# Two-layer graph network: edge features split ahead, b2 by ScalarE, scatter windows of 32

## The edit

The 64-wide edge features are split while the first layer runs: ScalarE and GpSimd make both parts on half-blocks that stand on 128 partitions, and the parts are stored to a DRAM tensor `eparts`, from which the gated layer loads them stacked (high on partitions 0 to 63, low on 64 to 127). The weights are then the stacked side's partner: the high weights twice, and the low weights twice. b2 no longer enters by a product with ones; ScalarE copies it into the two banks ahead of the W2 product, which adds to what is there. In the gated layer VectorE makes the remainder and the third part of a whole block in one instruction each, GpSimd's share of the third part is gone, and the gate's sum is one instruction over two PSUM banks. TensorE makes the gate's product ahead of the transposes. The scatter window is 32 nodes wide, not 64, in both layers. The buffers of the loop are allocated in another order, on multiples of 128 bytes.

```diff
-WIN = 64
+WIN = 32
...
+        eparts = nc.dram_tensor("eparts", [2, DE, TILES * P], F32, kind="Internal").ap()
...
-        bank = [ctx.enter_context(nc.psum_tensor(f"bank{i}", [P, 512], F32)) for i in range(8)]
+        low_banks = [ctx.enter_context(nc.psum_tensor(f"bank{i}", [P, 512], F32)) for i in range(2)]
+        u_banks = ctx.enter_context(nc.psum_tensor("u_banks", [P, 1024], F32))
+        high_banks = [ctx.enter_context(nc.psum_tensor(f"bank{i}", [P, 512], F32)) for i in range(4, 8)]
+        bank = low_banks + [u_banks[:, 0:512], u_banks[:, 512:1024]] + high_banks
...  SyncE
+            def load_attr(b, half, q):
+                if at_least(b, 2):
+                    sp.wait_ge(e_lo, b - 1)
+                w = tiles_of(b) * P // 2
+                for h in range(2):
+                    sp.dma_start(er[h * DE:(h + 1) * DE, q, 0:w], eaT[:, bass.ds(b * BLK + h * w, w)]).then_inc(e_loaded[q], 16)
+            def store_attr(b, half, q):
+                sp.wait_ge(e_lo, b + 1)
+                w = tiles_of(b) * P // 2
+                for h in range(2):
+                    sp.dma_start(eparts[:, :, bass.ds(b * BLK + h * w, w)].rearrange("n f e -> f n e"),
+                                 ex[h * DE:(h + 1) * DE, q, :, 0:w].bitcast(F32)).then_inc(e_stored[q], 16)
+            def step0(b, half, q):
+                if inside(b):
+                    load0(b, half, q)
+                if inside(b - 2):
+                    load_attr(b - 2, half - 1, q)
+                if inside(b - 4):
+                    store_attr(b - 4, half - 2, q)
             def load1(b, half, q):
                 if at_least(b, 2):
-                    sp.wait_ge(L[1]["lo_done"], b - 1)
+                    sp.wait_ge(L[1]["u_mm"], 2 * (b - 1))
+                    sp.wait_ge(L[1]["h_mm"], KD * (b - 1))
...
-                sp.dma_start(raw[0:DE, q, 0, 0:tiles_of(b) * P], eaT[:, bass.ds(b * BLK, tiles_of(b) * P)]).then_inc(loaded[1][q], 16)
-                sp.dma_start(raw[DE:P, q, 0, 0:tiles_of(b) * P], eaT[:, bass.ds(b * BLK, tiles_of(b) * P)]).then_inc(loaded[1][q], 16)
+                e = tiles_of(b) * P
+                sp.dma_start(xh[:, q, 0, 0:e].bitcast(F32), eparts.rearrange("n f e -> (n f) e")[:, bass.ds(b * BLK, e)]).then_inc(loaded[1][q], 16)
...  GpSimd
+            def attr_lo(b, q):
+                pool.wait_ge(e_hi, b + 1)
+                w = tiles_of(b) * P // 2
+                nc.gpsimd.tensor_tensor(ex[:, q, 1, 0:w], er[:, q, 0:w], ex[:, q, 0, 0:w].bitcast(F32),
+                                        ALU.subtract).then_inc(e_lo, 1)
             def step0(b, half, q):
                 gather(0, b, xtab, D)
                 if not isinstance(b, int) or b + 2 < NBLK:
-                    lo(0, b + 2, q, KD)
+                    lo(b + 2, q)
+                attr_lo(b, q)
...
-            def step1(b, half, q):
-                if not isinstance(b, int) or b + 1 < NBLK:
-                    gather(1, b + 1, ptab, 2 * D)
-                if inside(b - 2):
-                    part2_last(b - 2, q)
-                if not isinstance(b, int) or b + 1 < NBLK:
-                    lo(1, b + 1, 1 - q, 1)
...
-            for b in range(NBLK + 2):
-                step1(b, b // 2, b % 2)
+            for b in range(1, NBLK):
+                gather(1, b, ptab, 2 * D)
...  ScalarE
+            def attr_hi(b, half, q):
+                act.wait_ge(e_loaded[q], 32 * (half + 1))
+                if at_least(b, 2):
+                    act.wait_ge(e_stored[q], 32 * half)
+                w = tiles_of(b) * P // 2
+                nc.scalar.activation(ex[:, q, 0, 0:w], er[:, q, 0:w], ACT.Copy).then_inc(e_hi, 1)
...  first layer's step
-                    hi(0, b + 2, half + 1, q, KD)
+                    hi(b + 2, half + 1, q)
+                if inside(b):
+                    attr_hi(b, half, q)
...  gated layer
+            def seed(b, c):
+                if at_least(b, 1):
+                    act.wait_ge(L[1]["m_done"], 2 * (b - 1) + c + 1)
+                elif c == 0:
+                    act.wait_ge(opened, 1)
+                    act.wait_ge(s_b2, 32)
+                nc.scalar.activation(bank[4 + c][:, :].rearrange("p (t d) -> p t d", t=2), b2b[:, :, :], ACT.Copy).then_inc(L[1]["seeded"], 1)
             def step1(b, half, q):
-                if inside(b):
-                    rh(b, q, 0)
-                if inside(b):
-                    rh(b, q, 1)
-                if not isinstance(b, int) or b + 1 < NBLK:
-                    hi(1, b + 1, half + (q == 1), 1 - q, 1)
-                if inside(b - 1):
-                    gates(b - 1, 1 - q)
+                if not at_least(b, 1):
+                    seed(b, 0)
+                    seed(b, 1)
+                rh(b, q, 0)
+                rh(b, q, 1)
+                gates(b, q)
+                if at_least(b, 1):
+                    for c in range(pairs_of(b)):
+                        seed(b, c)
...  TensorE
-                    for n, v in enumerate((xh, xl)):
-                        mm = nc.tensor.matmul(bank[k][:, 0:e], wp[:, k * P:(k + 1) * P], v[:, q, 0, 0:e],
-                                              start=False, stop=(n == 1), skip_group_check=True)
+                    nc.tensor.matmul(bank[k][:, 0:e], wp_hi[:, k * P:(k + 1) * P], xh[:, q, 0, 0:e],
+                                     start=False, stop=False, skip_group_check=True)
+                    mm = nc.tensor.matmul(bank[k][:, 0:e], wp[:, k * P:(k + 1) * P], xh[:, q, 0, 0:e],
+                                          start=False, stop=True, skip_group_check=True)
...  c_tile
-                if t % 2 == 0 and at_least(b, 1):
-                    pe.wait_ge(L[1]["m_done"], 2 * (b - 1) + c + 1)
-                passes = [(ones_r[:, :], b2r[:, :])]
-                passes += [(v[:, q, k, t * P:(t + 1) * P], w2[w][:, k, :]) for k in range(KD) for v, w in ((hh, 0), (hh, 1), (hl, 0))]
+                if t % 2 == 0:
+                    pe.wait_ge(L[1]["seeded"], 2 * b + c + 1)
+                passes = [(v[:, q, k, t * P:(t + 1) * P], w2[w][:, k, :]) for k in range(KD) for v, w in ((hh, 0), (hh, 1), (hl, 0))]
...  gated layer's step
-                    if not at_least(b, 1):
-                        u_mm(b, q)
+                    if inside(b):
+                        u_mm(b, half, q)
                         th_mm(b, half, q)
-                    elif inside(b):
-                        th_mm(b, half, q)
-                        u_mm(b, q)
...  VectorE
+            def rest1(b, q):
+                dve.wait_ge(L[1]["m_done"], 2 * b + pairs_of(b))
+                m = mf[:, q, 0:tiles_of(b), :]
+                nc.vector.tensor_tensor(rf[:, q, 0:tiles_of(b), :], m, upper(m), ALU.subtract).then_inc(L[1]["rest_done"], 1)
+            def low1(b, q):
+                dve.wait_ge(L[1]["rest_done"], b + 1)
+                r = rf[:, q, 0:tiles_of(b), :]
+                nc.vector.tensor_tensor(low[:, q, 0:tiles_of(b), :], r, upper(r), ALU.subtract).then_inc(L[1]["mp2_done"], 1)
...  gated layer's step
                     if inside(b):
+                        gate_sum(b, half, q)
                         rl(b, q, 0)
-                    if inside(b - 2) and pairs_of(b - 2) == 2:
-                        part2(1, b - 2, q, 1)
-                    if inside(b):
                         rl(b, q, 1)
-                        gate_sum(b, half, q, 0)
-                        if pairs_of(b) == 2:
-                            gate_sum(b, half, q, 1)
                     if inside(b - 1):
                         m1(b - 1, 1 - q, 0)
                         if pairs_of(b - 1) == 2:
                             m1(b - 1, 1 - q, 1)
                         if not gen:
                             one_hot(1, b - 1, 1 - q, gen)
-                        rest(1, b - 1, 1 - q, 0)
+                        rest1(b - 1, 1 - q)
                     if inside(b - 3) and not gen:
                         add_window(1, b - 3, 1 - q, gen)
                     if inside(b - 1):
-                        if pairs_of(b - 1) == 2:
-                            rest(1, b - 1, 1 - q, 1)
-                        part2(1, b - 1, 1 - q, 0)
+                        low1(b - 1, 1 - q)
```

More of the change, by code:

```diff
@@ L147, in gnn_two_layers, with upper @@
         x1 = sb("x1", [NP, NT, D])
+        iota = sb("iota", [P, NWIN * WIN])
+        raw = sb("raw", [P, 2, KD, BLK])
+        xh = sb("xh", [P, 2, KD, BLK], F32R)
+        xl = sb("xl", [P, 2, KD, BLK], F32R)
+        xg = sb("xg", [P, 2, TPB, 2 * D])
+        mf_gate = sb("mf_gate", [P, 2, 2, TPB, D])
+        mf = mf_gate[:, 0, :, :, :]
+        gate = mf_gate[:, 1, :, :, :]
+        rf = sb("rf", [P, 2, TPB, D])
+        low = sb("low", [P, 2, TPB, D], BF16)
+        def upper(words):
+            return words.bitcast(BF16)[..., 1::2]
+        r1T = xg[:, :, :, :].rearrange("p a t d -> p (a t d)")[:, 0:KH * NODES].rearrange("p (k n) -> p k n", k=KH)
```

(104 more changed lines are left out.)

82 lines of the change are left out of this document (18 added, 64 removed).

## The computation

```python
def _L0_gnn_ref(node_feat, edge_feat, src, dst, We1, be1, We2, be2, Wn1, bn1, Wn2, bn2, eps):
    e = _mlp2(edge_feat, We1, be1, We2, be2)          # relu(x @ W1 + b1) @ W2 + b2
    msg = jax.nn.relu(node_feat[src] + e)
    out_h = jax.ops.segment_sum(msg, dst, num_segments=N_NODES)
    out = _mlp2((1.0 + eps[0]) * node_feat + out_h, Wn1, bn1, Wn2, bn2)
    return out

def _L1_gnn_ref(x, edge_index, edge_attr, W1, b1, W2, b2, Wg, bg, gamma, beta):
    src, dst = (edge_index[0], edge_index[1])
    ei = jnp.concatenate([x[src], edge_attr], axis=-1)
    core = jnp.maximum(ei @ W1 + b1, 0.0) @ W2 + b2
    gate = jax.nn.sigmoid(ei @ Wg + bg)
    msg = gate * core
    agg = jax.ops.segment_sum(msg, dst, num_segments=x.shape[0])
    ...  # layer norm of agg + x, times gamma, plus beta

x = _layernorm(x + _L0_gnn_ref(x, edge_attr_256, ...), axis=-1)
x = _layernorm(x + _L1_gnn_ref(x, edge_index, edge_attr_64, ...), axis=-1)
```

## Baseline

| | before |
|---|---|
| time, median of 3 runs | 882.04 us (881.91 to 882.31) |
| profiled execution: time, span | 883.08 us, 881.3 us |
| granted TensorE clock, mean | 0.977 |
| busy: TensorE, its weight loads | 835.2 us (95%), 760.3 us (86%) |
| busy: VectorE | 637.5 us (72%) |
| busy: ScalarE | 421.9 us (48%) |
| busy: GpSimd | 523.2 us (59%) |
| moved by DMA | 103.94 MB, mean 118 GB/s |

### One profiled run, no edit

The page is one execution under the profiler, slowest core; times in us unless marked ns, Lnnn a source line. Parts: engine busy times, 40 slices in busy tenths (PEclk is TensorE's granted clock), DMA queues, the critical chain, the costliest instruction groups (busy, mean ns, idle before and its releaser), DMA issues.

```text
span 881.3 us, 19951 instructions
## 1 busy us (share of the span) xinstructions
PE 835.2 (95%) x7118; PEld 760.3 (86%) x7118; DVE 637.5 (72%) x1082; ACT 421.9 (48%) x651; POOL 523.2 (59%) x459
## 2 busy tenths in 40 slices
PE   6999999999999999999999989799999999999981
PEld 5799988899988999888999976699999999899981
DVE  4486667666677666767667655189989989899884
ACT  4465566655656556565566432143333334343321
POOL 3675556555565555565555301588888888788830
PEclk9899999999999999999999999799999999999996
DMA  4842333222332223322232201566666666666610
GB/s 153 269 139 73 96 95 95 83 64 91 95 95 83 71 83 95 95 90 83 65 95 60 61 4 46 142 197 190 186 181 180 182 187 192 179 193 183 178 35 31
DMA packets 45707, 103.94 MB, mean 118 GB/s; under 512 B 7981, under 2 KB 13593, under 8 KB 45674
## 3 DMA queue, kind: packets, MB, share of 16 engines
q0 software_dynamic: 20864, 63.89, 24.9%
q1 hardware_dynamic: 24378, 39.62, 14.8%
q10 hardware_dynamic: 432, 0.00, 0.0%
HBM read 100.93 MB, written 2.56 MB: 117 GB/s over the span
## 4 chain that ended last, share of the span: by engine, by line
PE 63%; POOL 19%; issue 11%; DMA 3%; DVE 2%; SPq 0%; ACT 0%; ACTq 0%; POOLq 0%; DVEq 0%
PE bank L539 26%; PE bank L555 26%; POOL xg L304 15%; PE bank L523 4%; POOL low L346 2%; POOL xl L313 2%; PE bank L708 1%; DMA be2b<-in_be 1%; DMA xg<-ptab,src_all 1%; PE bank L574 1%; PE bank L640 1%; PE bank L611 1%; DMA ptab<-mf_gate 1%; PE bank L673 1%; PE bank L679 1%
## 5 line engine op out<-in xcount | busy, mean ns | idle before, releaser
L313 POOL TENSOR_TENSOR xl<-raw,xh 128x1024 fp32r<-128x1024 f32 (+2 forms) x81 | 147.5, 1821 | 174.4 <-ACT xh L384 174.4
L304 POOL DMA_INDIRECT xg<-xtab,src_all x162 | 178.4, 1101 | 63.7 <-issue 39.9
L304 POOL DMA_INDIRECT xg<-ptab,src_all x162 | 165.1, 1019 | 54.5 <-issue 44.1
L555 PE MATMUL bank<-we_h,hh 128*128 128x256 f32 x648 | 181.2, 280 | 0.0
L555 PE MATMUL bank<-we_l,hh 128*128 128x256 f32 x648 | 181.0, 279 | 0.0
L555 PE MATMUL bank<-we_h,hl 128*128 128x256 f32 x648 | 180.9, 279 | 0.0
L845 DVE TENSOR_TENSOR hl<-hf,hh 128x512 fp32r<-128x512 f32 (+1 forms) x164 | 114.1, 698 | 76.1 <-ACT hf L409 75.4
L870 DVE TENSOR_TENSOR low<-rf 128x512 bf16<-128x512 f32 (+1 forms) x162 | 150.8, 932 | 0.1
L539 PE MATMUL bank<-xh,we_h 128*128 128x512 f32 (+1 forms) x328 | 134.4, 410 | 8.5 <-issue 6.4
L479 ACT ACTIVATE hh<-bank 128x512 fp32r<-128x512 f32 (+1 forms) x82 | 48.6, 593 | 194.4 <-PE bank L679 194.4
L406 ACT ACTIVATE hh<-bank,be1c 128x512 fp32r<-128x512 f32 (+1 forms) x164 | 112.1, 684 | 50.4 <-PE bank L539 36.3
(11 more groups left out here) (120 smaller groups left out, 1769.8 us busy)
## 6 DMA issues: line engine op xcount, KB each, us to landing
raw<-in_efT SPq DMA_DIRECT2D x40, 512.0 KB, 3.9
raw<-in_eaT SPq DMA_DIRECT2D x80, 128.0 KB
xg<-xtab,src_all POOLq DMA_INDIRECT x162, 3.2
xg<-ptab,src_all POOLq DMA_INDIRECT x162
ptab<-mf_gate SPq DMA_DIRECT2D x5, 250.0 KB
wn<-in_Wn SPq DMA_DIRECT2D x2, 512.0 KB
xn<-in_x SPq DMA_DIRECT2D x1, 625.0 KB
xtab<-yn SPq DMA_DIRECT2D x1, 625.0 KB
```

The source lines that it names most:

```text
L304: nc.gpsimd.indirect_dma_start(xg[:, q, t, 0:width], None, table, bass.IndirectOffsetOnAxis(ap=src_all[:, b * TPB + t:b * TPB + t + 1].bit ...
L313: nc.gpsimd.tensor_tensor(xl[:, q, 0:n, 0:e], raw[:, q, 0:n, 0:e], xh[:, q, 0:n, 0:e].bitcast(F32), ALU.subtract).then_inc(L[k]["lo_done"], 1)
L555: mm = nc.tensor.matmul(bank[4 + c][:, (t % 2) * D:(t % 2 + 1) * D], v[:, q, k, t * P:(t + 1) * P], we2[w][:, k, :], start=(n == 0), stop= ...
```

## Forecast, written ahead of the run

The prediction took TensorE to bound the gated layer, with VectorE close behind, and TensorE to be busy for 99% of the first layer's stretch. Its sum was 882 - 20 - 3 + 1, 860 us, between 851 and 871.

## Timing with the edit

The edit saved 3.3% of the run time.

The changed kernel takes 852.07 us (median of 4 runs, 851.80 to 853.89), the kernel before 881.97 us in the same session. The ratio is 0.9668, with a 95% interval of 0.9651 to 0.9684, so it is 29.3 us faster (28 to 31).

What follows compares the result with a forecast made beforehand.

Steps and rivals of the forecast that it cites:

- What bounds the gated layer: Gated layer: TensorE bounds it at 6.93 us a block, busy 97%, with VectorE close behind at 90%.
- The b2 products, 0.47 us a block: Gated layer, TensorE: 4 of 28 matmuls taking 3.30 us go, 0.47 us a block, 19 us over 41 blocks.
- a term that the sum had with the wrong sign: Whole kernel: new hand-overs were expected to add 1 us to the time.
- 3 us of slack: ScalarE's seeding of PSUM with b2 was said to have about 3 us of slack.
- VectorE at 6.1 us a block: Gated layer: VectorE's busy time goes from 6.2 to about 6.1 us a block, under TensorE's 6.4.
- The window of 32: Both layers, 24 scatter matmuls: half the columns saves 0.08 us a block, 3 us for each layer.
- The first layer's 3 us: First layer: the added feature split hides behind TensorE, so only the window's 3 us come through.
- The rival named on the other side: First layer's split delays gathers or splits, TensorE waits 0.6 us in 41 blocks; gated layer near old pace; slower: 0.06.
- The price of 888 us: Kernel time forecast if the split holds up the first layer and VectorE or gathers hold the gated layer.
- the 20 us of the gated layer: Gated layer: 20 us won, after perhaps 0.05 of 0.55 us a block is lost where TensorE and VectorE meet.

## Afterwards

### Why the prediction was right in its range and short in its size

The forecast was 860 us with 851 to 871; the kernel took 852.07 us. Faster was right, and the gain was 29.3 us where 22 were forecast. That the time lies in the range, by 1.1 us, is in part luck: with the loop's buffers back at their old addresses the same change took 848.17 us, below the range, so a loss that the prediction did not have covered a gain that it did not have. The main cause of the measured outcome is that two streams of nearly the same length were shortened together in the gated layer: GpSimd's (7.0 us per block) and TensorE's (6.93 us per block). After the change a block takes 6.41 us, and 24.8 of the 29.2 us between the two profiled spans lie between the first and the last W2 product of that layer.

**What bounds the gated layer: the step that failed.** The prediction named TensorE as the bound with VectorE close behind, from 97% and 90% busy, and gave GpSimd's lost work no term of its own. The chain of waits of the kernel before ran through GpSimd from 576 to 600 us and again from 661 us on, in the same view in which the prediction read its 6.93 us between 650 and 658 us: gathers of 0.96 us with 0.30 us of issue between them, a third part of 0.64 us and a remainder of 1.3 us, one round every 7.0 us. Between 600 and 820 us GpSimd waited for other engines for 0.3 us in all. It was "busy" for only 84% of that stretch, and for 79% of the longer one that the prediction used, since the issue between its gathers is not counted, and so the busy shares hid it. With the b2 product removed alone the kernel won 7.1 us, and TensorE waited for gathered rows 34 times instead of 13. With GpSimd unloaded alone (the features split in the first layer, the third part made by VectorE in joined instructions, the gate's product first) it won 13.4 us. With the b2 product put back into the changed kernel it lost 15.7 us. So the product is worth 7.1 us while GpSimd is loaded and 15.7 us once it is not. In the gated layer's blocks, from the second block on and at the old window of 64, the product's removal alone won 5.2 us, the unloading alone 6.8 us, and both together 21.1 us. By whole times less of this shows: 7.1 and 13.4 us alone, 20.6 us together, where the pair also has the slower addresses (5.1 us, measured at the window of 32). VectorE did not hold TensorE up before: it waited 20.7 us for TensorE between 600 and 830 us, and TensorE never for it. Which piece of the unloading brought how much was not tried one by one.

**The b2 products, 0.47 us a block: right in size, and 19 us were not all to be had.** The 28 products of 3.30 us became 24 of 2.84 to 2.88 us. With GpSimd unloaded the whole amount came through in the steady blocks: with the product put back into the changed kernel two blocks took 13.78 us, without it 12.77, 0.50 us a block. Over the gated layer's W2 products that made 17.0 us, and 15.7 us of the time, since without the product that layer began 2.0 us later; why it did is not shown.

**Ahead of and behind the gated layer's products: a term that the sum had with the wrong sign.** The prediction charged 1 us for new hand-overs. In the changed kernel the first W2 product started 2.2 us earlier and 2.2 us less followed the last one's start. Of the seeding of b2 by ScalarE, for which the prediction gave 3 us of slack, TensorE waited once, for 0.4 us. With GpSimd unloaded alone, 1.1 us were won up to the second block, 6.8 us in the blocks and 1.8 us behind them.

**VectorE at 6.1 us a block: too low.** VectorE is busy for 183.49 of 190 us, which is 6.2 us of the 6.41 us period. It was forecast to stay under TensorE's need and does: TensorE waited for it nowhere between 600 and 820 us, and it waited 5.2 us for TensorE.

**The window of 32: right, 0.08 us a block forecast and 0.11 measured.** With the window put back to 64 the changed kernel took 8.6 us more (5.9 to 11.4), where 6 were forecast; 1.9 us of the difference is issue time at the kernel's end. The 24 scatter products went from 0.72 to 0.61 us, 30 to 25.4 ns each, for half the columns. The Trainium skill states in "TensorE: Matmul & The Clock Gate", section "Wait — 56ns, not 53.3ns?", that the distance of two matmuls never falls below about 25 ns however few columns they have. The trace agrees, with 25.4 ns at 32 columns. By that rule a window below 32 would bring TensorE next to nothing; no run here tried one.

**The first layer's 3 us: right as a mechanism, eaten by the addresses.** The split did hide: TensorE stayed busy for 99% of 100 to 560 us. The window gave 0.11 us per block there, and the new addresses of the buffers took 0.11 us per block in most blocks from the 48 products that follow (5.65 to 5.76 us), so that the layer's last product started at 510.6 us where it was 510.2 before. With the old addresses and all else of the change, the products took 5.65 us, the last one started at 506.6 us, and the kernel took 5.1 us less (848.17 us). This part of the change costs time; the prediction had said nothing of it. Which address or which buffer does it was not tried.

**The rival named on the other side did not come.** The split took 0.4 us of ScalarE per block as the prediction had it, and 1.2 us of GpSimd where it had 0.7; TensorE waited for neither engine between 100 and 500 us. The price of 888 us that the prediction put on this rival does not follow from its terms: 0.6 us in each of 41 blocks is 25 us, which with the gated layer at its old pace leads above 900 us. 888 comes out only if the 20 us of the gated layer are still won.

### What to carry to other kernels

Read the chain of waits over several blocks before you price a saving on the busiest engine. A stream of short instructions with issue time between them (four gathers and two differences, 84% busy) can set the period while TensorE shows 97%, and a saving on either alone is then cut short by the other: in the gated layer's blocks 5.2 and 6.8 us alone, 21.1 us together. Whole times show it less well (7.1 and 13.4 alone, 20.6 together), as the work ahead of and behind the blocks moves too. And a change that "only" moves buffers should be timed by itself: here it took back 5.1 us. Where an early start is claimed, look at the next block as well: here a first product 4.2 us earlier was followed by a second block only 1.1 us earlier.

### What the runs showed of the hardware that was not expected

- Addresses in SBUF changed the speed of TensorE. The same 48 float32r products took 5.65 to 5.66 us with their stationary tiles (`hh`, `hl`) at the old addresses and 5.76 us in most blocks (5.69 to 5.70 in the rest) at the new ones, in every trace with that layout, and the old layout brought 5.65 us back. The start-to-start distance went from 117.7 to 120 ns. The weights that stream through, `we2`, lie at the same place in both. The new addresses are multiples of 128 bytes and the old ones are 64 bytes past one, but the order of the buffers changed too, so which of the two it is stays open.
- VectorE and GpSimd held each other up for about a whole instruction. In the changed kernel with two differences added on GpSimd behind each block's gathers, a one-hot of 284 ns took 1,031 ns on average, and one that started while GpSimd's difference ran ended 0.17 us behind it; a gather's instruction of 0.95 us took 1.97 us when begun inside VectorE's remainder. The changed kernel shows the same: a gather begun at 645.66 us, 0.07 us behind the start of the remainder, took 1.97 us, while one begun at 639.19 us, 0.07 us ahead of it, took 0.98. The Trainium skill states in "SBUF — State Buffer", section "Who interferes with whom", that a VectorE instruction with two SBUF inputs contends with a GpSimd instruction that reads SBUF, its second input coming through the shared read interface. The trace agrees for the one-hot, which has two SBUF inputs.
- The cost of that depends on where the work stands. The two GpSimd differences fitted into a 7.0 us period in the kernel before; put behind the gathers of the changed kernel they made it 7.6 us and the kernel 45 us slower.
